# Attention and feed-forward block on eight cores: the first value weight moved to the head of the weight list, and its products ahead of the first projections

## The chip, the cores and the metric

The kernel runs on one Trainium2 chip, on all eight of its NeuronCores. Each core takes one of the eight batch rows and the full set of weights, so all cores run the same program on different data. The metric is the device time in microseconds (us) of the slowest core; lower is better.

## What is computed

Per core, for `x` of 512 tokens by 512 features, in float32:

```python
xn = layernorm(x)
q, k, v = xn @ Wq.T, xn @ Wk.T, xn @ Wv.T           # 16 heads of 128
q, k = rope(q), rope(k)
attn = softmax(causal(q @ k.T * scale))
att = (attn @ v) / 3.0 @ Wo.T
h = silu((xn @ gate_w.T) * gate_s) * ((xn @ up_w.T) * up_s)    # 1408 wide
out = x + att + (h @ down_w.T) * down_s
```

## The kernel before

**Numbers in two parts.** TensorE multiplies in the type float32r. To keep float32 accuracy the kernel splits each operand into a high part (a cast, on ScalarE, ACT in the profile) and a low part (what the cast lost: a subtraction, on VectorE, DVE, or on GpSimd, POOL). A product is then three matmuls: high by high, low by high, high by low. The reference is met by the sum of the three in PSUM.

**Units.** Every weight block of 128 x 512 is a unit, in the list `UNITS` (`unit_order`, L53): `("q", h, 0)` and `("k", h, 0)` are the query and key weights of head h; `("v", g, k)` is the value weight of head group g (four heads) for the k-th 128 input features; `("o", g, i)` is an output weight. SyncE (SP) loads them in this order into five stages (`load_unit`, L408; unit 5 goes into the mask's memory), one 256 KB DMA each. `split_w` of ACT (L738) makes the high part and `split_w` of POOL (L886) or of DVE (L945) the low part; `lo_engine` (L177) decides which of the two. `POINT` says at what point of the program a unit is split: `START`, or point A, B or C of head s.

**The start.** The normalised x goes through these steps for each of its four tiles of 128 tokens, called x0 to x3 here: load (`load_x`, L405), `statistics` and `variance` on DVE (L980, L984), variance plus epsilon and its power of -0.5 on POOL (`root`, L891), `normalise` on DVE (L988), four transposes on TensorE (`transpose_x`, L450), the high part on ACT (`split_x`, L744), the low part on DVE (`split_x`, L996). TensorE meanwhile runs matmuls on zeros (`warm_up`, L445, counts in `WARM_UPS`), first 24, then 6 and 3 between the first tiles. Queries and keys of head 0 are projected for two x tiles at a time (`first_high`, `first_low_query`, `first_low_inputs`, `first_low_key`, L463 to L484, 256 columns per matmul), the values of group 0 per x tile (`values_part`, `high_values`, `low_values`, L498 to L513, 512 columns per matmul), in banks p_y and p_v for x0 and x1.

**The order** of each engine is written out by hand: for TensorE at L653 to L675, for SP at L415 to L426, for ACT at L813 to L831, for POOL at L910 to L925, for DVE at L1090 to L1121. Each engine takes its instructions in this order, so that one that waits holds up all behind it.

**The heads.** For each head s TensorE does `scores(s)`, the projections of head s+1, `transpose_probs(s)` (after POOL's `normalise`, L898, has scaled the four blocks of probabilities), the values of the next group or an output projection, and `attend(s)`. POOL's order in a head is: normalise, the two products with the sine table, then its low parts of points A, B and C. After 16 heads come the last output projections and the feed-forward part.

Of the kernel before, what the change touches and what calls it, by code (L numbers as in the profile page):

```python
# [11 lines left out]
ALU = mybir.AluOpType  # L12
# [10 lines left out]
H = 16  # L23
# [3 lines left out]
KD = D // P  # L27
# [6 lines left out]
EPS = 1e-5  # L34
# [18 lines left out]
def unit_order():  # L53
    units = [("q", 0, 0), ("k", 0, 0)] + [("v", 0, k) for k in range(KD)]
    for g in range(G):
# [28 lines left out]

WARM_UPS = [24, 6, 3]

# [90 lines left out]
def lo_engine(u):  # L177
    point = POINT[u]
    if u <= SPARE_UNIT:
        return "pool" if u in (0, 2, 3) else "dve"  # L180
    turn = units_at(point).index(u)
    if point == START or point >= 3 * (H - 1):
        return ("pool", "dve")[turn % 2]
    return "dve" if turn == 0 and point % 3 != B else "pool"
# [51 lines left out]
def build(nc, x_dram, w_dram, ffns_dram, down_dram, const_dram, out):  # L236
    x_tiles = x_dram.rearrange("(t p) d -> t p d", p=P)
    out_tiles = out.rearrange("(t p) d -> t p d", p=P)
    with ExitStack() as ctx:
# [164 lines left out]
        def _(sp):  # L404
# [12 lines left out]
            load_unit(0)  # L417
            load_unit(1)
            load_x(2)
            load_x(3)  # L420
            load_unit(2)
            load_unit(3)
# [17 lines left out]
        def _(pe):  # L440
# [28 lines left out]
            def first_low_query(part):  # L469
                wait_unit("q", 0, 0)  # L470
                first_pass(part, 0, HI, LO)

            def first_low_inputs(part):
                pe.wait_ge(tr_lo, 2 * part + 2)
                mm = first_pass(part, 0, LO, HI, stop=True)
                if part:
                    mm.then_inc(qk_done[0], 1)
                first_pass(part, 1, LO, HI)
# [19 lines left out]
            def values_part(t, k, x_part, w_part):  # L498
                return pe.matmul(v_bank(0, t)[:], xt[:, x_part, k, t * P:(t + 1) * P], w_of(w_part, "v", 0, k),
                                 start=(k, x_part, w_part) == (0, HI, HI), stop=(k, w_part) == (KD - 1, LO))  # L500

            def high_values(t, ks):
                for k in ks:
# [5 lines left out]
            def low_values(t):  # L509
                for k in range(KD):  # L510
                    wait_unit("v", 0, k)
                    mm = values_part(t, k, HI, LO)
                mm.then_inc(v_done, 1)  # L513
# [142 lines left out]
            warm_up(1)  # L656
            transpose_x(1)
            warm_up(2)
            first_high(0)
            first_low_query(0)  # L660
            first_low_inputs(0)
            transpose_x(2)
            first_low_key(0)
            transpose_x(3)
            high_values(0, range(2))
            high_values(1, range(2))
            first_high(1)
# [69 lines left out]
        def _(act):  # L737
# [76 lines left out]
            split_units(first[0:1])  # L814
            split_x(0)
            split_x(1)
            split_units(first[1:3])
            split_x(2)
            split_units(first[3:4])
            split_x(3)  # L820
            split_units(first[4:6])
            swap_halves(0, 0)
# [6 lines left out]
            split_v(0, 2)  # L829
            split_units(first[8:])  # L830
            split_v(0, 3)  # L831
            sizes = [i for i in range(3 * J) if SIZE_ON[i] == "act"]
            first_sizes = [i for i in sizes if i < FIRST_SIZES]
            for s in range(H):
                g, t = divmod(s, HG)
                exps(s)
                if s < H - 1:
                    swap_halves(0, s + 1)
# [32 lines left out]
        def _(pool):  # L871
# [19 lines left out]
            def root(t):  # L891

                pool.wait_ge(ag, t + 1)
                nc.gpsimd.tensor_scalar(veps[:, t:t + 1], mv[:, t, 1:2], EPS, 1.0, ALU.add, ALU.mult).then_inc(ve, 1)
                pool.wait_ge(ve, t + 1)
# [17 lines left out]
            pool.wait_ge(xn_done, 2)  # L913
            split_w(first[0])
            root(2)
            root(3)
            pool.wait_ge(xn_done, TT)
            split_w(first[1])
            split_w(first[2])
# [24 lines left out]
        def _(dve):  # L944
# [39 lines left out]
            def variance(t):  # L984
                dve.wait_ge(st, t + 1)
                nc.vector.bn_aggr(mv[:, t], stats[:, t]).then_inc(ag, 1)

            def normalise(t):  # L988
# [263 lines left out]
```

## Time and profile before

| what | us |
|---|---|
| median of three runs | 332.26 |
| the runs | 331.73, 332.39, 332.26 |
| the profiled execution | 331.87 |
| its span on the slowest core, core 7 | 330.1 |
| spans of cores 0 to 7 | 329.2, 330.0, 329.9, 329.7, 330.0, 329.5, 330.0, 330.1 |

The span runs from the first to the last instruction of a core; the profiled execution's own time is 1.8 us longer. A row of the timeline gives start, duration, engine, source line, operation, output<-inputs, and in brackets how long the engine stood idle before it and what released it. PE is TensorE's matmuls, PEld its weight loads, SPq the issue of a DMA. In the chain of waits every piece is either work or "issue", and it leads back from the last instruction of the span to what it waited for.

### The profile page before, as it was taken

What the parts mean: (1) busy time and instruction counts of PE and PEld (TensorE: products, weight loads), DVE (VectorE), ACT (ScalarE), POOL (GpSimd) and SP (SyncE); (2) the same over time, 40 slices, a digit from 0 to 9 for tenths busy, and PEclk for the clock granted to TensorE, in tenths of its full rate; (3) what the DMA queues carried; (4) which work ended last, traced back from release to release, by engine and by line L of the source; (5) the groups of instructions that cost most, each with busy time, mean ns of one, the idle gap of its engine ahead of it and who ended that gap; (6) DMA issues with size and microseconds to landing.
All of it is one profiled execution on the core that took longest, in us unless ns stands there. A gap on an engine that the chain in (4) does not pass through costs nothing.

```text
span 330.1 us, 4888 instructions; the slowest of 8 cores (329.2 to 330.1 us)
## 1 busy us (share of the span) xinstructions
PE 323.5 (98%) x1639; PEld 275.3 (83%) x1639; DVE 219.4 (66%) x471; ACT 210.4 (64%) x457; POOL 173.3 (53%) x185
## 2 busy tenths in 40 slices
PE   8999999999999999999999999999999999999994
PEld 8788888888788888888888888888887878878883
DVE  4866859569666665858475656789999964661334
ACT  3567758679856564869464648698887766752220
POOL 3536655476955354496554545688977533310004
PEclk9999999999999999999999999999999999999999
DMA  7833321022640202146402020447447377100003
GB/s 173 267 71 95 99 65 38 28 64 90 166 115 12 68 0 64 34 95 158 98 0 66 6 60 28 130 118 175 134 121 178 101 179 184 32 0 2 0 1 131
DMA packets 15595, 28.41 MB, mean 86 GB/s; under 512 B 1872, under 2 KB 1872, under 8 KB 15568
## 3 DMA queue, kind: packets, MB, share of 16 engines
q1 hardware_dynamic: 15568, 28.07, 33.1%
q8 instruction: 15, 0.25, 0.3%
q14 instruction: 12, 0.10, 0.1%
HBM read 27.01 MB, written 1.05 MB: 85 GB/s over the span
## 4 chain that ended last, share of the span: by engine, by line
PE 73%; issue 12%; POOL 5%; DVE 4%; ACT 3%; DMA 1%; POOLq 0%; ACTq 0%; DVEq 0%
PE p_o L232 12%; PE p_v L232 12%; PE p_q L232 11%; PE p_k L232 11%; PE p_y L575 8%; PE p_sc L545 6%; PE p_sc L557 4%; POOL w_ring L888 2%; PE p_o L448 2%; DMA w_stage<-in_w 1%; PE p_y L232 1%; PE p_sc L539 1%; POOL probs L903 1%; ACT w_ring L742 1%; PE p_sc L232 1%
## 5 line engine op out<-in xcount | busy, mean ns | idle before, releaser
L888 POOL TENSOR_TENSOR w_ring<-w_stage,w_ring 128x512 fp32r<-128x512 f32 x60 | 76.8, 1301 | 51.6 <-ACT w_ring L742 50.2
L908 POOL TENSOR_TENSOR swap<-swap,sin 64x512 f32<-64x512 f32 x32 | 41.1, 1288 | 27.6 <-ACT swap L752 27.3
L742 ACT ACTIVATE w_ring<-w_stage 128x512 fp32r<-128x512 f32 x84 | 48.4, 628 | 9.0 <-DMA w_stage<-in_w 8.8
L903 POOL TENSOR_SCALAR probs<-probs,inv_sum 128x512 f32<-128x512 f32 (+1 forms) x64 | 37.3, 601 | 29.4 <-DVE inv_sum L1024 29.4
L762 ACT ACTIVATE probs<-probs,neg_max 128x512 f32<-128x512 f32 (+1 forms) x64 | 35.2, 553 | 26.3 <-DVE neg_max L1017 26.3
L232 PE MATMUL p_q<-xt,w_ring 128*128 128x512 f32 x204 | 49.6, 391 | 0.0
L232 PE MATMUL p_k<-xt,w_ring 128*128 128x512 f32 x204 | 49.2, 389 | 0.0
L232 PEld LDWEIGHTS p_k<-xt,w_ring 128*128 128x128 f32 x204 | 38.3, 188 | 8.0
L1017 DVE CUSTOM_DVE_ANT_0 probs<-p_sc,mask 128x512 f32<-128x512 f32 (+2 forms) x48 | 24.7, 556 | 28.8 <-PE p_sc L545 28.8
L232 PEld LDWEIGHTS p_q<-xt,w_ring 128*128 128x128 f32 x204 | 37.2, 188 | 7.2
L232 PE MATMUL p_o<-w_ring,y 128*128 128x512 f32 x156 | 38.4, 395 | 0.0
L232 PE MATMUL p_v<-w_ring,xt 128*128 128x512 f32 x144 | 36.0, 398 | 0.0
L575 PEld LDWEIGHTS p_y<-probs_t,v 128*128 128x128 f32 x192 | 30.9, 188 | 3.8 <-DVE probs_t L1038 0.6
L232 PEld LDWEIGHTS p_o<-w_ring,y 128*128 128x128 f32 x156 | 28.4, 188 | 5.4
L575 PE MATMUL p_y<-probs_t,v 128*128 128x512 f32 (+2 forms) x192 | 32.6, 318 | 0.2 <-DVE probs_t L1038 0.2
L232 PEld LDWEIGHTS p_v<-w_ring,xt 128*128 128x128 f32 x144 | 26.2, 188 | 5.0
L545 PE MATMUL p_sc<-qk 128*128 128x512 f32 (+2 forms) x144 | 28.4, 342 | 0.0
L545 PEld LDWEIGHTS p_sc<-qk 128*128 128x128 f32 x144 | 24.8, 188 | 2.9 <-DVE qk L1038 0.3
L1038 DVE TENSOR_TENSOR probs_t<-p_sc,probs_t 128x384 fp32r<-128x384 f32 (+1 forms) x48 | 27.0, 589 | 0.0
L770 ACT ACTIVATE probs_t<-p_sc 128x384 fp32r<-128x384 f32 (+1 forms) x48 | 23.5, 535 | 0.4
L947 DVE TENSOR_TENSOR w_ring<-w_stage,w_ring 128x512 fp32r<-128x512 f32 x24 | 23.3, 972 | 0.3 <-ACT w_ring L742 0.3
L1028 DVE TENSOR_TENSOR p_q<-p_q,cos 64x512 f32<-64x512 f32 x16 | 11.1, 691 | 18.4 <-ACT swap L752 18.3
(145 smaller groups left out, 513.3 us busy)
## 6 DMA issues: line engine op xcount, KB each, us to landing
w_stage<-in_w SPq DMA_DIRECT2D x96, 256.0 KB, 3.0
acc<-in_x SPq DMA_DIRECT2D x4, 256.0 KB, 4.6
out<-acc SPq DMA_DIRECT2D x4, 256.0 KB, 2.7
mask<-in_w SPq DMA_DIRECT2D x1, 256.0 KB, 8.3
down_s<-in_down_s SPq DMA_DIRECT2D x1, 256.0 KB, 3.6
cos<-in_const SPq DMA_DIRECT2D x1, 128.0 KB, 7.8
sin<-in_const SPq DMA_DIRECT2D x1, 128.0 KB, 8.0
gu_s<-in_ffns SPq DMA_DIRECT2D x1, 11.0 KB, 3.7
```

Source lines behind the costliest of these rows:

```text
L232: mm = pe.matmul(out, w(a), x(b), start=start and i == 0, stop=stop and i == len(passes) - 1)
L545: mm = pe.matmul(p_sc[bank][:, at:at + width], qk[:, 0, q_part, i * P:(i + 1) * P], qk[:, 1, k_part, 0:width], start=q_part == LO, stop=k_ ...
L575: mm = pe.matmul(p_y[:, j * P:], v[:, g % 2, v_part, j, h * DH:(h + 1) * DH], probs_t[:, p_part, cols], start=j == first and v_part == LO, ...
L742: nc.scalar.activation(w_part(u, HI), staged(u), ACT.Copy).then_inc(w_hi, 1)
L762: nc.scalar.activation(probs[:, cols], probs[:, cols], ACT.Exp, bias=neg_max[:, r:r + 1], scale=-1.0, accum_out=row_sum[:, r:r + 1]).then_ ...
L770: nc.scalar.activation(probs_t[:, HI, cols], p_sc[bank][:, 0:width], ACT.Copy).then_inc(pt_hi, 1)
L888: nc.gpsimd.tensor_tensor(w_part(u, LO), staged(u), w_part(u, HI).bitcast(F32), ALU.subtract).then_inc(w_lo["pool"], 1)
L903: nc.gpsimd.tensor_scalar(probs[:, cols], probs[:, cols], inv_sum[:, r:r + 1], 1.0, ALU.mult, ALU.mult).then_inc(prob_done, 1)
L908: nc.gpsimd.tensor_tensor(swap[0:2 * ROT, c], swap[0:2 * ROT, c], sin[:], ALU.mult).then_inc(qk_sin[c], 1)
L947: nc.vector.tensor_tensor(w_part(u, LO), staged(u), w_part(u, HI).bitcast(F32), ALU.subtract).then_inc(w_lo["dve"], 1)
L1017: nc.vector.tensor_tensor_reduce(out=probs[:, score_cols(i)], in0=p_sc[bank][:, at:at + width], in1=added, scale=-SCALE, scalar=3.0e38, op ...
L1038: nc.vector.tensor_tensor(to, bank, hi.bitcast(F32), ALU.subtract).then_inc(signal, 1)
```

## The change

`("v", 0, 0)` becomes unit 0; `("q", 0, 0)` is unit 1 and `("k", 0, 0)` unit 2. SP issues three weights instead of two before x2 and x3. TensorE multiplies the first value weight with x0 and x1 as soon as each has its high part, then its low parts, ahead of or between the first projections; the second run of warm-up matmuls is 2 long instead of 6. ACT takes its splits in a new order, and the last of the units of `START` moves behind the exponentials of head 0. Variance plus epsilon goes from POOL to DVE. And the low part of an output weight that is the first of its group and is split at a point C before the last head goes to DVE; this holds for `("o", 0, 0)`, split after head 3, and `("o", 1, 0)`, split after head 7.

```diff
 def unit_order():
-    units = [("q", 0, 0), ("k", 0, 0)] + [("v", 0, k) for k in range(KD)]
+    units = [("v", 0, 0), ("q", 0, 0), ("k", 0, 0)] + [("v", 0, k) for k in range(1, KD)]
...
-WARM_UPS = [24, 6, 3]
+WARM_UPS = [24, 2, 3]
...
     if u <= SPARE_UNIT:
-        return "pool" if u in (0, 2, 3) else "dve"
+        return "pool" if u in (0, 1, 3) else "dve"
     turn = units_at(point).index(u)
+    if point < 3 * (H - 1) and point % 3 == C and UNITS[u][0] == "o" and UNITS[u][2] == 0:
+        return "dve"
...
             load_unit(0)
             load_unit(1)
+            load_unit(2)
             load_x(2)
             load_x(3)
-            load_unit(2)
             load_unit(3)
...
+            def first_value_parts(t, x_part):
+                pe.wait_ge([tr_hi, tr_lo][x_part], t + 1)
+                pe.wait_ge(w_hi, INDEX["v", 0, 0] + 1)
+                values_part(t, 0, x_part, HI)
+
+            def first_value_low():
+                wait_unit("v", 0, 0)
+                for t in range(2):
+                    values_part(t, 0, HI, LO)
...
             def low_values(t):
-                for k in range(KD):
+                for k in range(1, KD):
...
             transpose_x(1)
+            first_value_parts(0, HI)
             warm_up(2)
+            first_value_parts(1, HI)
             first_high(0)
+            first_value_parts(0, LO)
+            first_value_parts(1, LO)
+            first_low_inputs(0)
             first_low_query(0)
-            first_low_inputs(0)
             transpose_x(2)
+            first_value_low()
             first_low_key(0)
             transpose_x(3)
-            high_values(0, range(2))
-            high_values(1, range(2))
+            high_values(0, [1])
+            high_values(1, [1])
             first_high(1)
...
             split_units(first[0:1])
             split_x(0)
+            split_units(first[1:2])
             split_x(1)
-            split_units(first[1:3])
+            split_units(first[2:4])
             split_x(2)
-            split_units(first[3:4])
+            split_units(first[4:5])
             split_x(3)
-            split_units(first[4:6])
+            split_units(first[5:6])
...
-            split_units(first[8:])
+            split_units(first[8:-1])
             split_v(0, 3)
...
                 exps(s)
+                if s == 0:
+                    split_units(first[-1:])
...
             def root(t):
 
-                pool.wait_ge(ag, t + 1)
-                nc.gpsimd.tensor_scalar(veps[:, t:t + 1], mv[:, t, 1:2], EPS, 1.0, ALU.add, ALU.mult).then_inc(ve, 1)
                 pool.wait_ge(ve, t + 1)
...
             root(1)
             pool.wait_ge(xn_done, 2)
             split_w(first[0])
+            split_w(first[1])
             root(2)
             root(3)
             pool.wait_ge(xn_done, TT)
-            split_w(first[1])
             split_w(first[2])
...
             def variance(t):
                 dve.wait_ge(st, t + 1)
                 nc.vector.bn_aggr(mv[:, t], stats[:, t]).then_inc(ag, 1)
+                dve.wait_ge(ag, t + 1)
+                nc.vector.tensor_scalar(veps[:, t:t + 1], mv[:, t, 1:2], EPS, None, ALU.add).then_inc(ve, 1)
```

TensorE at the start, before, from the last warm-up matmuls (p_o<-y) on. The transposes write p_sc and p_o, the projections p_q and p_k, the value products p_y (x0) and p_v (x1):

```order
L448 MATMUL p_o<-y 128x256 x3
L459 MATMUL p_q<-xt,w_ring 128x256 x4
L459 MATMUL p_k<-xt,w_ring 128x256 x4
L459 MATMUL p_q<-xt,w_ring 128x256 x8
L459 MATMUL p_k<-xt,w_ring 128x256 x4
L453 MATMUL p_sc<-ident,probs 128x128 x4
L459 MATMUL p_k<-xt,w_ring 128x256 x4
L453 MATMUL p_o<-ident,probs 128x128 x4
L499 MATMUL p_y<-w_ring,xt 128x512 x4
L499 MATMUL p_v<-w_ring,xt 128x512 x4
L459 MATMUL p_q<-xt,w_ring 128x256 x4
```

The same engine in the changed kernel, its rows with the changed kernel's line numbers, from behind the first high products of the query and key of x0 and x1 to the transposes of x3 and what follows them. Ahead of these rows stand two single value matmuls with high parts alone (x0's and x1's) on either side of the 3 warm-up matmuls:

```order
L501 MATMUL p_y<-w_ring,xt 128x512
L501 MATMUL p_v<-w_ring,xt 128x512
L461 MATMUL p_q<-xt,w_ring 128x256 x4
L461 MATMUL p_k<-xt,w_ring 128x256 x4
L461 MATMUL p_q<-xt,w_ring 128x256 x4
L455 MATMUL p_sc<-ident,probs 128x128 x4
L501 MATMUL p_y<-w_ring,xt 128x512
L501 MATMUL p_v<-w_ring,xt 128x512
L461 MATMUL p_k<-xt,w_ring 128x256 x4
L455 MATMUL p_o<-ident,probs 128x128 x4
L501 MATMUL p_y<-w_ring,xt 128x512 x2
L501 MATMUL p_v<-w_ring,xt 128x512 x2
```

Six of the value matmuls stand ahead of the transposes of x3, two of them ahead of these rows, and the run behind the transposes is four long instead of eight.

ACT at the start, before and then changed, from the first weight to the first swap of the rotary step. Rows with w_ring are high parts of weights, rows with xt those of x tiles:

```order
L742 ACTIVATE w_ring<-w_stage 128x512
L746 ACTIVATE xt<-p_sc 128x4x128 x2
L742 ACTIVATE w_ring<-w_stage 128x512 x2
L746 ACTIVATE xt<-p_sc 128x4x128
L742 ACTIVATE w_ring<-w_stage 128x512
L746 ACTIVATE xt<-p_o 128x4x128
L742 ACTIVATE w_ring<-w_stage 128x512
L742 ACTIVATE w_ring<-mask 128x512
```

```order
L759 ACTIVATE w_ring<-w_stage 128x512
L763 ACTIVATE xt<-p_sc 128x4x128
L759 ACTIVATE w_ring<-w_stage 128x512
L763 ACTIVATE xt<-p_sc 128x4x128
L759 ACTIVATE w_ring<-w_stage 128x512 x2
L763 ACTIVATE xt<-p_sc 128x4x128
L759 ACTIVATE w_ring<-w_stage 128x512
L763 ACTIVATE xt<-p_o 128x4x128
L759 ACTIVATE w_ring<-mask 128x512
```

The high part of x1 now stands behind that of the query weight, that of x2 behind those of the key weight and the second value weight, and that of x3 behind that of the third value weight.

POOL between heads 3 and 4, before (first fence) and changed (second); the rows with w_ring are low parts of weights, those with probs the normalisation of head 4:

```order
L908 TENSOR_TENSOR swap<-swap,sin 64x512 x2
L888 TENSOR_TENSOR w_ring<-w_stage,w_ring 128x512 x5
L903 TENSOR_SCALAR probs<-probs,inv_sum 128x512
L903 TENSOR_SCALAR probs<-probs,inv_sum 128x384
L903 TENSOR_SCALAR probs<-probs,inv_sum 128x256
```

```order
L926 TENSOR_TENSOR swap<-swap,sin 64x512 x2
L908 TENSOR_TENSOR w_ring<-w_stage,w_ring 128x512 x4
L921 TENSOR_SCALAR probs<-probs,inv_sum 128x512
L921 TENSOR_SCALAR probs<-probs,inv_sum 128x384
L921 TENSOR_SCALAR probs<-probs,inv_sum 128x256
```

One low part fewer stands ahead of the normalisation; it is DVE's now.

## Rows read from the trace of the kernel before

**Rows 1.** Page: busy time by engine, and one group of its list.

```profile
PE 323.5 (98%) x1639; PEld 275.3 (83%) x1639; DVE 219.4 (66%) x471; ACT 210.4 (64%) x457; POOL 173.3 (53%) x185
...
L903 POOL TENSOR_SCALAR probs<-probs,inv_sum 128x512 f32<-128x512 f32 (+1 forms) x64 | 37.3, 601 | 29.4 <-DVE inv_sum L1024 29.4
```

**Rows 2.** Timeline, PE weight loads, core 7: start us, us, engine line op, tiles.

```profile
79.67 1.65 PEld L545 LDWEIGHTS p_sc<-qk 128*128 128x128 f32 x9
...
87.42 1.07 PEld L557 LDWEIGHTS p_sc<-ident,probs 128*128 128x128 f32 x10 [0.62 <-POOL probs L903]
...
95.77 1.74 PEld L545 LDWEIGHTS p_sc<-qk 128*128 128x128 f32 x9
...
111.54 0.64 PEld L545 LDWEIGHTS p_sc<-qk 128*128 128x128 f32 x3
```

**Rows 3.** Chain of waits, core 7, first 17 us: start us, us, what.

```profile
9.73 0.61 DVE stats L982
...
10.90 0.56 POOL rstd L896
...
11.49 0.56 DVE probs L993
...
12.09 0.66 PE p_sc L453 x4
...
13.43 0.44 PE p_o L453 x4
13.86 1.05 PE p_y L499 x4
14.91 0.92 PE p_v L499 x4
15.83 0.47 PE p_q L459 x4
```

**Rows 4.** Landings of x3 and the first value weight, core 7, tile view by DMA.

```profile
L406 SPq DMA_DIRECT2D acc<-in_x x1: 429/429/429, 3.1 to 3.1; - x1
...
DMA to landing us min/median/max: 7.1/7.1/7.1
...
L413 SPq DMA_DIRECT2D w_stage<-in_w x1: 429/429/429, 3.6 to 3.6; - x1
...
DMA to landing us min/median/max: 6.9/6.9/6.9
```

**Rows 5.** Landing of the third value weight, core 6, tile view of its DMA.

```profile
L413 SPq DMA_DIRECT2D w_stage<-in_w x1: 738/738/738, 4.6 to 4.6; - x1
...
DMA to landing us min/median/max: 10.6/10.6/10.6
```

**Rows 6.** Timeline, core 7, steps of the start.

```profile
8.40 0.60 ACT L746 ACTIVATE xt<-p_sc 128x512 fp32r<-128x512 f32 x1 [0.55 <-PE p_sc L453]
...
9.05 0.74 PE L459 MATMUL p_q<-xt,w_ring 128*128 128x256 f32 x4 [0.32 <-ACT xt L746]
...
10.46 0.66 DVE L982 BATCH_NORM_STATS2 stats<-acc 128x6 f32<-128x512 f32 x1
...
11.95 0.68 DVE L947 TENSOR_TENSOR w_ring<-w_stage,w_ring 128x512 fp32r<-128x512 f32 x1
```

**Rows 7.** Timeline, core 7, around the transposes of head 4.

```profile
79.31 5.05 POOL L888 TENSOR_TENSOR w_ring<-w_stage,w_ring 128x512 fp32r<-128x512 f32 x4 [1.25 <-ACT w_ring L742]
...
83.13 0.17 DVE L1024 RECIPROCAL inv_sum<-row_sum 128x2 f32<-128x2 f32 x1 [0.36 <-ACT probs L762]
...
84.33 3.04 POOL L903 TENSOR_SCALAR probs<-probs,inv_sum 128x512 f32<-128x512 f32 x4
```

**Rows 8.** Timeline, core 2, first head: the landing, the transposes that waited.

```profile
29.71 0.63 ACT L742 ACTIVATE w_ring<-w_stage 128x512 fp32r<-128x512 f32 x1 [2.22 <-DMA w_stage<-in_w]
...
35.49 0.64 PEld L557 LDWEIGHTS p_sc<-ident,probs 128*128 128x128 f32 x6 [0.65 <-POOL probs L903]
```

**Rows 9.** Windows: core 1 at the start. Columns us, busy by engine, PEclk, DMA.

```profile
6.00:8.00 2.00, 1.22 (x11) 1.21 (x11) 1.16 (x3) 1.19 (x2) 0.96 (x3) 1.00 1.04 238
```

More of the change, by code:

```diff
@@ L470, in first_low_query @@
                 wait_unit("q", 0, 0)
-                first_pass(part, 0, HI, LO)
+                first_pass(part, 0, HI, LO, stop=part == 0)
             def first_low_inputs(part):
                 pe.wait_ge(tr_lo, 2 * part + 2)
-                mm = first_pass(part, 0, LO, HI, stop=True)
+                mm = first_pass(part, 0, LO, HI, stop=part == 1)
                 if part:
```

## The prediction

> **What bounds the kernel now.** I read the page first: the matmuls of TensorE cover 98% of the span, and no other engine is over two thirds [rows 1]. So the time is TensorE's own work plus the few places where it waits, and the views that matter are those that show these places. There are two that the change touches.
>
> The first is in the timeline of the weight loads at head 4. Two heads with the same work, from scores to scores, take 95.77 - 79.67 = 16.10 us and 111.54 - 95.77 = 15.77 us; the first holds the one wait for POOL's probabilities, 0.62 us on the weight loads [rows 2]. The wait costs 16.10 - 15.77 = 0.33 us.
>
> The second is the start. In the chain of waits the path leaves TensorE between its early products and the transposes of x2: it runs over DVE's statistics (9.73), POOL's power (10.90) and DVE's normalisation (11.49) to the transposes at 12.09. From there to the first products of x2 and x3 at 15.83 it is TensorE's own, except that the first four value matmuls take 1.05 us where the next four take 0.92 [rows 3]. The first product of all starts at 9.05, after 0.32 us of waiting for ACT's high part of x1 [rows 6]. From 15.83 on, TensorE goes on without a wait of note up to the heads.
>
> **What each part costs, on core 7.** Prices: a value matmul 0.92 / 4 = 0.23 us, four projection matmuls 0.47, four transposes 0.44 [rows 3]; bn_stats 0.66, a subtraction of a weight on DVE 0.68 [rows 6]; a small DVE operation 0.17 [rows 7].
>
> *The loads.* Six loads stand between the same two points; I take it that a place in the queue keeps its landing time. x2 then has x3's old place, 3.1 + 7.1 = 10.2 us, and x3 has that of the first value weight, 3.6 + 6.9 = 10.5 us [rows 4].
>
> *The path of x2 and x3.* The variance step on DVE saves POOL's operation and its signal but adds 0.17 us and a wait on DVE's own result; its shortest price on the path is 0, its longest 0.2 per tile. bn_stats of x2 can start at 10.24, ends at 10.92, aggregate and veps end at 11.35 and POOL's power at 11.98 (0.56 of work behind 0.08 of signal). DVE does the statistics of x3 meanwhile, to 12.35, so x2 is normalised at 12.27 instead of 11.49. Its transposes come at 12.89 instead of 12.09, 0.8 later. The low part of the key weight ends at 13.42 and x3 is normalised at 13.88; both are ready before TensorE asks for them.
>
> *TensorE.* From 12.89: transposes 0.48, two value matmuls 0.46, four key matmuls 0.48, transposes of x3 0.44, four value matmuls 0.92. The first products of x2 and x3 start at 15.67 instead of 15.83, a gain of 0.16. Six value matmuls have gone ahead of the transposes of x3 but only four were taken out between there and 15.83; the other two come out of the run behind, 2 x 0.23 = 0.46. The start gives 0.62 us in all. Its ends: if TensorE never waits after 9.05, the same list (five value matmuls, then 24 projection matmuls, 8 transposes and four value matmuls: 1.15 + 2.82 + 0.88 + 0.92, and some 0.1 where they change over) ends at 14.9, and the gain is 0.93 + 0.46 = 1.4. If x2's lateness comes through twice, once more on ACT, it is 0. I take 0.62, since landings and durations are those of the nearest rows.
>
> *The warm-ups.* Four fewer remove work that delays the transposes of x1 today. But in the new order ACT does the query weight's high part between x0 and x1, so x1's high part stays at 8.40 to 9.00 [rows 6]: gain 0. If the query weight is late on a core, up to 0.4 us is lost ahead of 9.05, inside the ends above.
>
> *Head 4.* POOL does four low parts without a break from 79.31 to 84.36, only then the four blocks of probabilities to 87.37, while the first sums were there at 83.13 + 0.17 = 83.30 [rows 7]. With three low parts POOL is free at 83.1 and starts at 83.34. Four blocks take 4 x 0.60 = 2.4 us by their mean [rows 1] and 3.04 beside one of DVE's subtractions [rows 7]; beside two, 3.04 + (3.04 - 2.40) = 3.7 us at worst, which ends at 87.0, and 85.7 at best. TensorE without its wait asks at 87.42 - 0.62 = 86.80. Its worst leaves 0.25 of the wait, so the gain lies between 0.33 and 0.33 - 0.25 = 0.08. I take 0.31, near the upper end, because before the change 0.62 of waiting cost only 0.33, so a small remainder is hidden. DVE's added 0.68 us goes into its idle time before the next cosine product. In the list of who waited for whom, the weight loads of core 7 wait for POOL's probabilities once only, at head 4, so at head 8 `("o", 1, 0)` brings and costs nothing; if that cover failed it would cost one subtraction, 0.7 us.
>
> *The last unit of the start behind the exponentials.* On core 7 the transposes of head 0 don't wait. On core 2 ACT stood 2.22 us before a landing, and the transposes then 0.65 us [rows 8]; cores 2 and 4 show this. The slowest core has no part in it: 0 in the sum, and a cover against a late landing.
>
> **Sum.** 0.62 + 0.31 = 0.93 us. The profiled execution took 331.87 and becomes 330.94; the median of the runs lies 0.39 above it, so the forecast is 332.26 - 0.93 = **331.3 us**. A difference of 0.2%, 0.66 us, is about what a measurement of this kernel can tell from none, so the limit is 331.6.
>
> **Rivals.**
>
> *Nothing waits any more.* If x2 and x3 land before DVE is done with the low part of x1 (9.73 [rows 3]), the whole 1.4 of the start is gained: 332.26 - 1.4 - 0.31 = 330.55. For it: other cores may have the places in the queue earlier than core 7. Against it: the slowest core counts. Chance 0.20.
>
> *The x tiles bound the start.* The lateness of x2 goes on through ACT's longer queue and the start gains nothing: 332.26 - 0.31 = 331.95. For it: x2 is now one place later and x3 too, and two cores of eight suffice to bring it into each run. Chance 0.27.
>
> *A late weight holds the x tiles, the slower side.* On ACT the high part of x3 now stands behind that of the third value weight. It comes at landing + 0.63 (a high part [rows 8]) + 0.60 (x3's, as that of x1 [rows 6]), so the first products of x2 and x3 start about 1.2 us after that landing. On core 6 it landed at 4.6 + 10.6 = 15.2 us [rows 5], which makes 16.4. The kernel is slower than before once this start is later than 15.83 + 0.46 + 0.31 = 16.6, that is for a landing after 15.4, and 0.2% slower for one after 16.1. A landing at 16.5 gives 332.26 + 1.1 = 333.4. For it: one core of eight is 0.2 us short of the first point. Against it: no core reaches it. Chance 0.07.
>
> *TensorE's clock.* The start has 4 warm-up matmuls less, and a wait before x2's transposes. On core 1 TensorE was busy 1.22 of 2 us between 6 and 8, and the granted clock stayed at 1.00 there, which is the level of 2.4 GHz [rows 9]. If the thinner start let it fall to 1.2 GHz until the first products of x2 and x3, the list of 5.9 us above would take twice that: 331.3 + 5.9 = 337.2. The Trainium skill, TensorE: Matmul & The Clock Gate, section "Part 1: The HAM clock gate", says that the throttled clock is the default and that only activity releases it, so by that page fewer warm-ups speak for this rival; the row on core 1 speaks against it, and the measurement decides. Chance 0.03.
>
> **How the numbers follow.** The forecast (start gains 0.4 to 0.9, so 331.0 to 331.55) has 0.43, nothing waits 0.20, x tiles bound 0.27, late weight 0.07, clock 0.03. Faster by over 0.2% are the first two: 0.63. Within 0.2% is the third: 0.27. Slower are the last two: 0.10. The range goes from 330.6 (nothing waits) to 332.3 (x tiles bound and no gain at head 4) and leaves out the last two and the edges of the others.
>
> **What would show it.** In the changed kernel's trace: DVE's statistics of x2 start when it lands, near 10.2, not at 9.65; x2's transposes near 12.9, with TensorE idle before them; the first products of x2 and x3 near 15.7 and scores of head 0 near 26.8 instead of 27.4; the wait for POOL at head 4 gone, and scores to scores there 15.8 us; clock at 1.00 throughout the start. I am wrong if those first products are later than 16.0 on the typical core, if the low parts on DVE push POOL's fourth block of head 4 beyond 86.8, or if time comes back in a head that had no wait.

## The result, and the profile after

| | before | changed |
|---|---|---|
| median of 8 runs each, us | 332.28 (331.73 to 332.43) | 331.24 (330.60 to 331.82) |
| profiled execution | 331.87 | 331.14 |
| spans of cores 0 to 7 | see above | 328.8, 328.9, 329.4, 328.5, 328.7, 328.5, 328.3, 329.2 |

The ratio is 0.9970, with a 95% interval of 0.9956 to 0.9984: faster by 1.04 us or 0.30%, where 331.3 was forecast.

The shares on the page stay as they were [rows 1]. The page of the changed kernel, busy time by engine:

```profile
PE 322.7 (98%) x1635; PEld 275.1 (84%) x1635; DVE 222.2 (67%) x477; ACT 210.2 (64%) x457; POOL 171.1 (52%) x179
```

So the gain must be in waits again. The timeline of core 7 of the changed kernel, the steps of the start (columns as in [rows 6]; `xt` are the parts of x tiles, `w_ring` those of weights, `p_y` and `p_v` the value sums of x0 and x1):

```profile
7.69 0.63 ACT L759 ACTIVATE w_ring<-w_stage 128x512 fp32r<-128x512 f32 x1 [5.60 <-DMA w_stage<-in_w]
...
9.23 0.59 ACT L763 ACTIVATE xt<-p_sc 128x512 fp32r<-128x512 f32 x1
...
9.85 0.69 DVE L1019 TENSOR_TENSOR xt<-p_sc,xt 128x512 fp32r<-128x512 f32 x1 [0.32 <-ACT xt L763]
...
9.87 0.50 PE L501 MATMUL p_v<-w_ring,xt 128*128 128x512 f32 x1 [0.16 <-ACT xt L763]
9.97 0.66 PEld L461 LDWEIGHTS p_q<-xt,w_ring 128*128 128x128 f32 x4
...
10.46 0.69 DVE L1000 BATCH_NORM_STATS2 stats<-acc 128x6 f32<-128x512 f32 x1
...
12.49 0.55 DVE L1013 TENSOR_SCALAR probs<-acc,mv,rstd 128x512 f32<-128x512 f32 x1
...
13.09 0.66 PE L455 MATMUL p_sc<-ident,probs 128*128 128x128 f32 x4
...
15.80 0.53 PEld L461 LDWEIGHTS p_q<-xt,w_ring 128*128 128x128 f32 x4 [0.20 <-ACT xt L763]
```

The transposes of x2 at 13.09 carry no wait. The windows of the same core say the same from the other side (columns as in [rows 9]):

```profile
8.00:10.00 2.00, 1.22 (x8) 0.74 (x6) 0.84 (x2) 2.00 (x5) 1.53 (x2) 1.00 1.03 320
10.00:12.00 2.00, 2.00 (x15) 1.87 (x16) 1.93 (x5) 0.34 (x1) 1.37 (x2) 1.00 0.77 257
12.00:14.00 2.00, 2.00 (x17) 1.88 (x16) 1.93 (x6) 0.85 (x2) 0.99 (x2) 1.00 1.04 212
14.00:16.00 2.00, 2.00 (x14) 1.68 (x14) 1.01 (x3) 1.75 (x4) 1.30 (x1) 1.00 1.01 248
```

From 10 to 16 us TensorE is busy 6.00 of 6.00 us at a granted clock of 1.00. Its waiting is all ahead of 10 us. Core 2 was the slowest of this execution; its chain of waits (columns as in [rows 3]) leads from the first value weight over ACT's casts of x0, the query weight and x1 to TensorE, and then stays on TensorE:

```profile
7.42 0.63 ACT w_ring L759
...
9.06 0.49 ACT xt L763
...
9.60 0.51 PE p_v L501
...
15.77 0.50 PE p_q L461 x4
```

Head 4 on core 7 of the changed kernel, weight loads, from scores to scores, as in [rows 2]:

```profile
79.45 1.65 PEld L557 LDWEIGHTS p_sc<-qk 128*128 128x128 f32 x9
...
86.62 1.24 PEld L569 LDWEIGHTS p_sc<-ident,probs 128*128 128x128 f32 x10
...
95.11 1.75 PEld L557 LDWEIGHTS p_sc<-qk 128*128 128x128 f32 x9
...
110.87 1.26 PEld L557 LDWEIGHTS p_sc<-qk 128*128 128x128 f32 x6
```

and POOL beside it, as in [rows 7]:

```profile
79.09 3.81 POOL L908 TENSOR_TENSOR w_ring<-w_stage,w_ring 128x512 fp32r<-128x512 f32 x3 [1.25 <-ACT w_ring L759]
83.17 3.00 POOL L921 TENSOR_SCALAR probs<-probs,inv_sum 128x512 f32<-128x512 f32 x4 [0.28 <-DVE inv_sum L1044]
```

Three low parts instead of four, the probabilities 3.72 us behind the scores, and no wait on the weight loads. The head takes 95.11 - 79.45 = 15.66 us instead of 16.10.

The same points on all eight cores (means, us; up to head 4 each is the start of a weight load in the timeline):

| | before | changed | difference |
|---|---|---|---|
| first projection | 9.11 | 9.42 | +0.31 |
| from there to the first projection of x2 and x3 | 6.50 | 5.93 | -0.57 |
| from there to the scores of head 0 | 11.97 | 11.39 | -0.58 |
| so: scores of head 0 at | 27.58 | 26.74 | -0.84 |
| head 0 (13.6 before on cores 2 and 4 alone) | 13.25 | 13.14 | -0.11 |
| head 4 | 16.08 | 15.66 | -0.42 |
| from TensorE's last work to the last instruction | 4.18 | 4.45 | +0.27 |
| last instruction at | 329.81 | 328.80 | -1.01 |

The second row is the telling one. The same 40 matmuls (24 of projections, 8 transposes, 8 of values) stand between its two points before and after, so it shows waiting. On six of eight cores it is 5.82 to 5.93 us now, whenever the first projection starts (core 7: 9.97 to 15.80; core 1: 9.36 to 15.29). Before, it was 6.38 to 6.52 on seven cores. The list that was priced at 5.85 us "if TensorE never waits" also holds x1's first value product, which stands ahead of the first projection; from that product on the six cores take 5.93 to 6.04 us.

On the other two cores a wait is left. On core 3 (6.25 us) the statistics of x3 waited for its landing, the normalisation of x2 stands behind them on DVE, and TensorE waited for it. On core 5 (6.14 us) ACT waited for the third value weight, and TensorE for the high part of x3 behind it:

```profile
11.01 0.69 DVE L1000 BATCH_NORM_STATS2 stats<-acc 128x6 f32<-128x512 f32 x1 [0.32 <-DMA acc<-in_x]
...
12.64 0.42 PEld L455 LDWEIGHTS p_sc<-ident,probs 128*128 128x128 f32 x4 [0.49 <-DVE probs L1013]
```

```profile
14.00 0.63 ACT L759 ACTIVATE w_ring<-w_stage 128x512 fp32r<-128x512 f32 x1 [0.56 <-DMA w_stage<-in_w]
...
15.17 0.53 PEld L461 LDWEIGHTS p_q<-xt,w_ring 128*128 128x128 f32 x4 [0.51 <-ACT xt L763]
```

A weight load can start well ahead of its matmul (on core 7 before, 15.45 and 15.67 for the first products of x2 and x3). By the starts of the matmuls themselves the first three parts are +0.54, -0.97 and -0.41 us, with the same sum of -0.84.

On two of the three chips that the experiments below ran on, the granted clock stood below 1.00 in much of the run (means of 0.94 to 0.97 on all cores of the first, 0.98 on cores 0 to 3 of the second, where the kernel before took 345.54 and 336.84 us), though in the first 16 us on cores 2 and 6 of one kernel only, so of these two groups starts, waits and cores at 1.00 are read and not the times.

### The profile page after: what moved, and what is told of

Its sections match the earlier page's. It is cut to its first block, busy times and chain, and to the rows that moved or that the text cites. A ratio compares the mean times of both kernels' runs of the same rounds, so it can differ in the third digit from the quotient of the medians.

```text
span 329.4 us, 4884 instructions; the slowest of 8 cores (328.3 to 329.4 us)
## 1 busy us (share of the span) xinstructions
PE 322.7 (98%) x1635; PEld 275.1 (84%) x1635; DVE 222.2 (67%) x477; ACT 210.2 (64%) x457; POOL 171.1 (52%) x179
## 3 DMA queue, kind: packets, MB, share of 16 engines
HBM read 27.01 MB, written 1.05 MB: 85 GB/s over the span
## 4 chain that ended last, share of the span: by engine, by line
PE 83%; issue 11%; DMA 2%; POOL 2%; ACT 1%; POOLq 0%; SPq 0%; DVE 0%; ACTq 0%; DVEq 0%
PE p_v L234 14%; PE p_q L234 14%; PE p_k L234 14%; PE p_o L234 13%; PE p_y L587 9%; PE p_sc L557 8%; PE p_sc L569 5%; DMA w_stage<-in_w 2%; PE p_sc L551 1%; PE p_y L234 1%; PE p_v L501 1%; PE p_sc L234 1%; PE p_q L461 1%; PE p_k L461 1%; POOL w_ring L908 1%
## 5 line engine op out<-in xcount | busy, mean ns | idle before, releaser
L908 POOL TENSOR_TENSOR w_ring<-w_stage,w_ring 128x512 fp32r<-128x512 f32 x58 | 74.3, 1300 | 52.5 <-ACT w_ring L759 51.8
L965 DVE TENSOR_TENSOR w_ring<-w_stage,w_ring 128x512 fp32r<-128x512 f32 x26 | 25.7, 999 | 0.3 <-ACT w_ring L759 0.3
```

The costliest lines, as they stand in the source:

```text
L908: nc.gpsimd.tensor_tensor(w_part(u, LO), staged(u), w_part(u, HI).bitcast(F32), ALU.subtract).then_inc(w_lo["pool"], 1)
L965: nc.vector.tensor_tensor(w_part(u, LO), staged(u), w_part(u, HI).bitcast(F32), ALU.subtract).then_inc(w_lo["dve"], 1)
```

## The experiments

Three groups ran on three chips, each beside the kernel before. The changed kernel itself ran beside the third group only. Of the second group cores 4 to 7 stayed at a granted clock of 0.99 to 1.00.

Beside medians I use one quieter measure, the **core median**: the median of the eight spans of an execution, then the median over all executions. It is not moved by one late core.

### First group: what sets the start

**TensorE takes the first value weight's products late.** All else is the changed kernel. This parts the early products from the new order of loads and casts.

```diff
-            first_value_parts(0, HI)
             warm_up(2)
-            first_value_parts(1, HI)
             first_high(0)
-            first_value_parts(0, LO)
-            first_value_parts(1, LO)
...
-            first_value_low()
...
-            high_values(0, [1])
-            high_values(1, [1])
+            high_values(0, range(2))
+            high_values(1, range(2))
...
-                for k in range(1, KD):
+                for k in range(KD):
```

> The changed kernel, but TensorE takes all products of the first value weight at the old place, behind the transposes of x3; loads, casts and warm-ups stay changed. Mine (the gain of the start is the early value products, which fill the wait for x1 and for x2): six value matmuls come back behind the transposes of x3, two of them in the later run; scores of head 0 start 26.74 + 6 x 0.23 = 28.1 us on the mean of the cores at most, less what TensorE now waits in front of x2's transposes, at least 27.6; head 4 stays at 15.66. Time 332.0 to 332.6. Rival A (the gain comes from the new order of loads and casts and the shorter warm-up, the value products only fill): scores start at 26.7 to 27.0, time about 331.3.

Measured: 346.14 us against 345.54 of before, both at lowered clocks, so the time settles nothing. Scores of head 0 on cores 4 to 7, at a granted clock of 0.99 to 1.00 up to there, at 27.54, 27.52, 27.47 and 27.58, where the changed kernel has them at 26.56 to 27.19. The whole gain of the start goes with these products.

**x2 and x3 ahead of the key weight.**

```diff
-            load_unit(2)
             load_x(2)
             load_x(3)
+            load_unit(2)
```

> The changed kernel, but x2 and x3 are loaded ahead of the key weight, behind the query weight. Mine (after the change DVE's statistics of x2 start when DVE is free on the typical core, at 9.5 to 9.8, and only on cores 2, 4 and 7 when x2 lands, at 10.1 to 10.5): on these three cores up to 0.6 us is won there, but the key weight lands one to two places later, 9.5 to 10.5 instead of 8.2 to 9.4, and its high part holds the first key products, which stood at 10.3. Scores of head 0 start within 0.3 of 26.74 on the mean, later rather than earlier; time 331.2 to 331.7. Rival B (the landing of x2 bounds the start): scores start 0.3 to 0.6 earlier and the time falls to 330.8.

Measured: 345.36 us, at lowered clocks again. x2 is normalised at 11.76 in the mean (12.00 in the changed kernel), but its transposes come only at 13.92, the first products of x2 and x3 at 16.73 and the scores at 28.48. These three hold falls of the clock (cores 2 and 6 at the start, others behind 16 us). On the six other cores the transposes come at 13.41 and the first products at 16.17, each 0.8 us behind the changed kernel, and on cores 4, 5 and 7, at 1.00 up to 28 us, the scores at 27.78, 27.65 and 27.17 against 26.88, 26.56 and 27.19. I had expected 0.3 at most. The timeline of PE, core 4 of this kernel:

```profile
9.32 0.64 PE L461 MATMUL p_q<-xt,w_ring 128*128 128x256 f32 x4
11.27 0.74 PE L461 MATMUL p_k<-xt,w_ring 128*128 128x256 f32 x4 [1.30 <-ACT w_ring L759]
```

The first key product stands ahead of the transposes in TensorE's order, so an earlier x2 is worthless while the key weight is late: the place in the queue is worth more to the key weight. Nor is x2's landing the bound in either kernel. Its statistics wait for no landing on any core and start 1.23 us behind x1's cast in both means; the 0.24 us at the normalisation are mostly x1's cast, which came 0.17 us earlier here. In the changed kernel x2 had landed at 9.6, 9.5 and 10.0 on cores 2, 4 and 7, and its statistics started at 10.19, 10.14 and 10.46, so the reason given for these cores in the expectation was wrong as well.

**The output weight's low part back on POOL (changed kernel), and on DVE alone (kernel before).**

```diff
-    if point < 3 * (H - 1) and point % 3 == C and UNITS[u][0] == "o" and UNITS[u][2] == 0:
-        return "dve"
```

> The changed kernel with the low parts of the output weights (0, 0) and (1, 0) back on POOL. Mine: head 4 takes 16.08 us again instead of 15.66, with the wait of TensorE for POOL's probabilities of about 0.6 on the weight loads; head 8 unchanged at 15.76; start unchanged at 26.7. Time 0.42 above the changed kernel, 331.6 to 331.7. Rival C (the wait at head 4 goes with the earlier start, since POOL's work is then spread in another way): head 4 stays at 15.66 and the time at 331.2.

The second takes the kernel before and adds only these two lines:

```diff
+    if point < 3 * (H - 1) and point % 3 == C and UNITS[u][0] == "o" and UNITS[u][2] == 0:
+        return "dve"
```

> The kernel before with only the two output weights' low parts on DVE. Mine: head 4 15.66 instead of 16.08, start unchanged at 27.6, heads of cores 2 and 4 with their wait at head 0; time 332.3 - 0.42 = 331.9. Rival C: head 4 stays at 16.08, time 332.3.

Measured: 344.81 and 344.46 us. With the low part on POOL the weight loads at head 4 waited 0.35 us on core 2 and 0.36 on core 5, but not on core 0; with it on DVE, on none of the three. But with TensorE at a lower clock head 4 took 17.0 us in the mean in both, so the time says nothing. The first of the two was repeated below; the kernel before with this edit alone was not.

### Second group: smaller parts of the start

Here the core median of cores 4 to 7 is 329.55 us for the kernel before.

**Variance plus epsilon back on POOL.**

```diff
+                pool.wait_ge(ag, t + 1)
+                nc.gpsimd.tensor_scalar(veps[:, t:t + 1], mv[:, t, 1:2], EPS, 1.0, ALU.add, ALU.mult).then_inc(ve, 1)
...
-                dve.wait_ge(ag, t + 1)
-                nc.vector.tensor_scalar(veps[:, t:t + 1], mv[:, t, 1:2], EPS, None, ALU.add).then_inc(ve, 1)
```

> The changed kernel with variance plus epsilon back on POOL. Mine: the path of x2 loses 0.1 at most either way, since a DVE operation of 0.15 us and its wait take the place of a POOL operation of 0.19 and a signal: DVE's statistics of x3 start 0.2 earlier, the power of x2 starts 0.1 later, x2 is normalised within 0.1 of 12.00 on the mean of the cores. Scores of head 0 within 0.1 of 26.74; time 331.1 to 331.4. Rival D (the move of the variance step is the gain of the start): scores 0.3 or more later, time 331.6 or more.

**Six warm-up matmuls again.** `WARM_UPS = [24, 6, 3]`.

> The changed kernel with 6 instead of 2 warm-up matmuls ahead of the transposes of x1. Mine: the transposes of x1 end 4 x 0.13 = 0.4 later at most, at about 8.4, and since ACT casts the query weight between x0 and x1 until 9.0, the first projection moves by 0 to 0.3; scores of head 0 0 to 0.3 later than 26.74; clock 1.00 either way. Time 331.2 to 331.5. Rival E (fewer warm-ups cost clock): the granted clock in the first 16 us rises and the time falls.

**ACT casts x2 ahead of the next weight, and x3 too.**

```diff
-            split_units(first[2:4])
+            split_units(first[2:3])
             split_x(2)
-            split_units(first[4:5])
+            split_units(first[3:4])
             split_x(3)
-            split_units(first[5:6])
+            split_units(first[4:6])
```

> The changed kernel, with ACT's cast of x2 ahead of that of the second value weight and that of x3 ahead of the third. Mine: a late landing of the third value weight no longer holds x3; on the typical core the first products of x2 and x3 stay at 15.35, because the second value weight's products stand ahead of them and wait for its cast, now 0.6 later, at about 14.6; on cores with a late landing (after 13.5) they come up to 0.3 earlier. Scores of head 0 within 0.1 of 26.74 on the mean, maximum 0.1 to 0.3 lower; time 331.0 to 331.3. Rival F (ACT's order bounds the start): mean 0.3 earlier, time 330.8.

**The last unit's cast back ahead of the exponentials of head 0.**

```diff
-            split_units(first[8:-1])
+            split_units(first[8:])
...
-                if s == 0:
-                    split_units(first[-1:])
```

> The changed kernel with the last weight cast of the start back ahead of the exponentials of head 0. Mine: exponentials of head 0 wait for its landing again; head 0 takes 13.14 on most cores and 13.3 to 13.7 on those where the landing is late (two of eight before); as the time is that of the slowest core, 0 to 0.4 more: 331.2 to 331.6. Rival G (the cover does nothing): head 0 at 13.14 on all cores.

| | us (before 336.84) | x2 normalised | first x2, x3 products | scores of head 0, cores 4 to 7 | core median, cores 4 to 7 |
|---|---|---|---|---|---|
| variance step on POOL | 336.32 | 11.61 | 15.07 | 26.33, 26.79, 26.36, 26.28 | 328.55 |
| six warm-ups | 336.03 | 11.88 | 15.19 | 26.57, 26.50, 26.93, 26.64 | 328.57 |
| ACT: x ahead of weights | 336.02 | 12.00 | 15.31 | 26.78, 27.02, 26.67, 26.96 | 328.55 |
| last cast ahead | 335.85 | 11.93 | 15.25 | 26.63, 26.74, 26.80, 26.16 | 328.75 |

None of the four moves the end by what a run can tell: they stand within 0.2 us of each other and 0.8 to 1.0 below the kernel before. The changed kernel stood 1.05 below it on the third chip (below). The warm-ups and ACT's order do nothing, as forecast. With the variance step on POOL, x2 is normalised 0.3 us earlier than in its neighbours, more than I had expected, yet the core median is no better. The last cast ahead of the exponentials lengthens head 0 on cores 4 to 7 to 13.15, 13.49, 13.51 and 13.38 us from 13.14: the move is a cover, worth up to 0.4 us on a core where the weight is late.

### Third group: the same questions on an undisturbed chip

**The changed kernel again** (no edit), **the values late, the low part on POOL, and the variance step on POOL** (edits as above), beside 25 runs of the kernel before.

> The changed kernel itself, unchanged, as the mark for the three kernels of this group on one chip. Both theories: head 4 at 15.66 us on undisturbed cores, scores of head 0 at 26.4 to 27.2, about 1.0 us (0.3%) below the kernel before.

> Early products of the first value weight put back behind the transposes of x3, all else as changed. Mine: its scores of head 0 started at 27.5 on the cores with full clock in the first run, so 0.8 is lost; time 0.8 to 0.9 above the changed kernel and within 0.3 of the kernel before. Rival A (new order of loads and casts is the gain): equal to the changed kernel.

> Low parts of the output weights (0, 0) and (1, 0) back on POOL, all else as changed. Mine: head 4 at 16.08 instead of 15.66 on undisturbed cores, with TensorE waiting for POOL's probabilities; time 0.4 above the changed kernel. Rival C: head 4 at 15.66 and the time equal.

> Variance plus epsilon back on POOL, all else as changed; the candidate for a better version. In its first run x2 was normalised at 11.61 on the mean of the cores instead of 12.00, and the first products of x2 and x3 started at 15.07 instead of 15.35. Mine now: 0.2 to 0.3 below the changed kernel in scores of head 0, and 0.1 to 0.3 in time. Rival: the first run's difference is the scatter of the landings, and start and time equal those of the changed kernel.

| | median us (range, runs) | ratio, 95% | scores of head 0, mean | head 4 | core median |
|---|---|---|---|---|---|
| before | 332.08 (331.65 to 334.40, 25) | | | | 329.65 |
| changed | 331.47 (330.76 to 333.08, 7) | 0.9981, 0.9964 to 0.9998 | 26.65 | 15.66 | 328.60 |
| values late | 332.25 (331.69 to 334.68, 13) | 1.0003, 0.9993 to 1.0013 | 28.06 | 15.66 | 329.55 |
| low part on POOL | 331.49 (330.82 to 333.86, 12) | 0.9974, 0.9960 to 0.9989 | 26.89 | 16.08 | 328.90 |
| variance step on POOL | 330.82 (330.57 to 331.41, 5) | 0.9965, 0.9952 to 0.9978 | 26.37 | 15.66 | 328.40 |

Two of the means of the scores hold one core with a late first weight and a lowered clock: without core 0 it is 27.66 with the values late, and without core 3 26.48 with the low part on POOL.

*Values late.* Without the early products the core median is 0.95 us above the changed kernel's. Not all of this is the start: this kernel keeps head 4 at 15.66 and yet is only 0.10 below the kernel before. In the profiled execution TensorE's last work ends at 325.11 us in the mean without core 0 (325.63 before), but the last instruction stands 4.69 us behind it instead of 4.18. In the timeline of core 7 of this kernel the wait stands where it stood before the change:

```profile
10.84 0.64 PE L461 MATMUL p_q<-xt,w_ring 128*128 128x256 f32 x4
...
12.21 0.66 PE L455 MATMUL p_sc<-ident,probs 128*128 128x128 f32 x4 [0.73 <-DVE probs L1008]
```

TensorE has run out of work and waits 0.73 us for x2 to be normalised. The early value products are the work that fills this hole. The first projection to the first product of x2 and x3 takes 6.57 us in the mean here (6.50 without core 0), 5.89 in the changed kernel beside it.

*Low part on POOL.* The weight loads of core 7 of this kernel show the old wait:

```profile
79.31 1.65 PEld L555 LDWEIGHTS p_sc<-qk 128*128 128x128 f32 x9
87.06 1.07 PEld L567 LDWEIGHTS p_sc<-ident,probs 128*128 128x128 f32 x10 [0.61 <-POOL probs L919]
95.39 1.74 PEld L555 LDWEIGHTS p_sc<-qk 128*128 128x128 f32 x9
```

and POOL the four low parts, 78.94 to 84.01, ahead of the probabilities:

```profile
78.94 5.07 POOL L906 TENSOR_TENSOR w_ring<-w_stage,w_ring 128x512 fp32r<-128x512 f32 x4 [1.26 <-ACT w_ring L757]
83.97 3.04 POOL L919 TENSOR_SCALAR probs<-probs,inv_sum 128x512 f32<-128x512 f32 x4
```

Head 4 is 16.07 or 16.08 us on all eight cores against 15.66, and the weight loads wait 0.61 or 0.62 us on all eight. Head 8, where the other output weight stands, takes 15.76 us before, changed and here (cores 0, 2 and 7), so that one brings and costs nothing. The medians differ by 0.02 us only; the core median shows 0.30 of the 0.42. So the mechanism is shown in the trace on every core, while its worth in the time of the slowest core is below the scatter of these runs.

*Variance step on POOL.* This was the best version measured: 1.26 us below before, 0.65 below the changed kernel, whose interval it overlaps. But it started with a head start that the edit doesn't explain: the first projection stands at 9.14 against 9.37. Its distance to the first products of x2 and x3 is 5.73 to 5.76 us on four cores instead of 5.82 to 5.84 on seven cores of the changed kernel: some 0.08 us belong to the edit. Core 7 of this kernel shows the small step on POOL and what hangs on it:

```profile
10.31 0.19 POOL L914 TENSOR_SCALAR veps<-mv 128x1 f32<-128x1 f32 x1 [0.43 <-DVE mv L1006]
...
10.58 0.55 POOL L916 TENSOR_TENSOR rstd<-veps,half 128x1 f32<-128x1 f32 x1
...
11.17 0.55 DVE L1013 TENSOR_SCALAR probs<-acc,mv,rstd 128x512 f32<-128x512 f32 x1 [0.15 <-POOL rstd L916]
```

From statistics to normalisation x2 takes 11.17 - 9.32 = 1.85 us, against 12.49 - 10.46 = 2.03 in the changed kernel, because DVE doesn't do this step for x2 and x3 ahead of the normalisation. TensorE passes on less than half of these 0.18 us. Whether the rest of the 0.65 is this edit or the scatter of landings stays open; in the second group this kernel's core median was that of its neighbours.

## Why the prediction was right, and where it was not

The direction, the two places and the time were right; the start's gain was composed otherwise than I had worked it out. On core 7, whose rows the sum was made of, the start gave only 0.22 us (scores at 27.19 instead of 27.41), as its first weight was cast at 7.69 instead of 5.21; the 0.84 is the mean of the cores.

*The path of x2 (right in length, wrong in start).* I priced it at 2.03 us from statistics to normalisation (10.24 to 12.27) and it took 2.03. But I let it start with the landing of x2, near 10.2. It landed at 10.0 on core 7 and at 9.1 to 9.6 on the others, and on no core did the statistics wait for it; they stand behind DVE's low part of x1, on core 7 at 10.46 and on five cores at 9.5 to 9.9. This is the step that failed: "a place in the queue keeps its landing time" was read off one core, and the landing was made the bound of a step that x1's path through ACT and DVE sets.

*TensorE (wrong, too low).* I forecast a wait before x2's transposes, and a gain of 0.16 up to the first products of x2 and x3. On six of the eight cores there was hardly any wait: the stretch took 5.93 us instead of 6.50 in the mean, and with x1's value product it was close to the never-waiting list on those six (5.93 to 6.04 against 5.85). That is the mechanism of the rival "nothing waits".

*The first projection (wrong, too high).* I gave x1's high part no delay. The first projection came 0.31 us later. 0.10 of it is x1's first value product, now ahead of it (from x1's cast to the projection 0.75 us instead of 0.65); the other 0.21 is ACT's cast of x1 itself, 8.67 instead of 8.46 in the mean. ACT cast the first weight at 6.85 in the mean, before at 6.40, and on five cores x0's cast followed straight behind that. Since this point moved between executions (6.65 in the changed kernel's second profile), I can't say what of the 0.21 belongs to the change. This loss is 0.31 of the 0.55 us by which the rival's 1.4 us of start were missed. Another 0.16 is a misreading: 15.83 is a start of the chain of waits, and the same matmul starts at 15.67 in the timeline.

*The two matmuls fewer in the run behind (right).* 0.46 forecast, 0.41 measured by the starts of the matmuls. The table's 0.58 comes from its weight loads: on core 7 those of the first products of x2 and x3 ran 0.22 us ahead of the matmuls before (15.45 and 15.67) and 0.07 now (15.80 and 15.87). In all the start gave 0.84 where I had 0.62: -0.31 + 0.57 + 0.58.

*Head 4 (right, mis-sized).* Priced at 0.31 with 0.33 as the most; measured 0.42 to 0.44. The upper bound was drawn from head 5 as "the same work", 15.77 us. Head 5 still takes 15.76 in the changed kernel (95.11 to 110.87), while head 4 without its wait takes 15.66. The neighbour was 0.1 us longer by itself. The four blocks took 3.00 us beside two subtractions of DVE, not up to 3.7; what grew was DVE's subtraction behind them, 1.77 us instead of 0.71 beside POOL's sine product, and TensorE didn't wait for it. The probabilities began 3.72 us behind the scores (3.67 forecast) and the weight loads came 7.17 behind them (7.13 forecast).

*Warm-ups, ACT's order, the last cast: 0.* Right by the second group; the last cast is a cover, and shortened head 0 on cores 2 and 4 by 0.45 us in the profiled executions, off the slowest core.

*What was given back.* Start, head 0 and head 4 give 0.84 + 0.11 + 0.42 = 1.37 in the mean. 0.27 went between TensorE's last work and the last instruction, and 0.11 in the last part of TensorE's work (80.09 instead of 79.98 us; core 0 alone 80.74). The former varied between 4.16 and 4.70 us in kernels with the same end, so no part of the change is seen in it. The near hit of 331.3 owes something to this: two terms were too low by 0.22 and 0.11, and the ends took 0.38 back.

*The rivals.* "The x tiles bound the start" falls, as no statistics of x2 in the changed kernel waited for a landing (in three of the kernels of the experiments one core of eight did, for 0.16 to 0.30 us); on core 3 x3's landing cost some 0.4 us of the start. "A late third value weight" came true in small on core 5, where the first products of x2 and x3 waited 0.51 us at 15.17, some 0.3 us more than the 0.20 on core 7, where the cast of x3 waited for TensorE's transposes and not for a landing. Neither came near the 16.6 us that would have made the kernel slower. TensorE's clock stayed at 1.00 on core 7 of the changed kernel, and did fall in others, as told below.

## What to carry to other kernels

An engine at 98% can still be sped up by moving work that is already on its list into a wait near the start: ask which operands are ready earliest, and load those first. Before a landing, a cast or a small step on another engine is made the bound, follow the path back on all cores and add up the bound engine's own list next to it; where both come out within 0.1 us, shortening either alone gives little (here 0.18 us less on x2's path gave some 0.08). And a head that serves as the yardstick for one with a wait has to be shown to be equal without the wait.

## What the runs showed of the hardware

**The clock rival exists, on single cores.** After long waits at the start TensorE fell to its lower level on four cores of these runs. In the kernel with the low part on POOL, on core 3, the first weight was late. Timeline:

```profile
8.95 0.63 ACT L757 ACTIVATE w_ring<-w_stage 128x512 fp32r<-128x512 f32 x1 [6.86 <-DMA w_stage<-in_w]
...
10.11 0.50 PE L499 MATMUL p_y<-w_ring,xt 128*128 128x512 f32 x1 [2.10 <-ACT xt L761]
...
11.71 1.05 PE L459 MATMUL p_q<-xt,w_ring 128*128 128x256 f32 x4
...
14.78 0.64 PE L459 MATMUL p_k<-xt,w_ring 128*128 128x256 f32 x4
```

and its windows:

```profile
6.00:9.00 3.00, 1.52 (x10) 1.11 (x10) 0.85 (x2) 0.05 (x1) 0.71 (x1) 1.00 1.02 310
9.00:11.40 2.40, 1.14 (x5) 0.89 (x6) 0.99 (x2) 2.40 (x5) 1.68 (x2) 0.90 0.99 299
11.40:15.40 4.00, 4.00 (x21) 3.71 (x22) 3.80 (x10) 0.81 (x2) 2.20 (x3) 0.63 0.89 214
15.40:20.00 4.60, 4.60 (x36) 4.24 (x35) 2.30 (x4) 2.23 (x4) 1.28 (x1) 1.00 0.47 126
```

Four projection matmuls take 1.05 us at 1.2 GHz and 0.64 at 2.4, and the level falls after the 2.10 us of idling and comes back while TensorE is busy without a break. The scores of head 0 stand at 29.80 here and at 26.10 to 26.74 on the other seven cores, and this core set the time of that execution, 333.86. The same fall showed on core 0 with the values late (0.63 from 12 to 16 us, after a wait of 3.80, scores at 30.87), and on cores 2 and 6 with the x tiles ahead of the key weight, here core 6:

```profile
8.00:11.60 3.60, 1.81 (x9) 1.33 (x9) 3.10 (x7) 1.66 (x4) 2.76 (x3) 1.00 1.02 332
11.60:15.60 4.00, 3.96 (x18) 3.77 (x19) 1.70 (x4) 0.63 (x1) 2.09 (x2) 0.57 0.92 238
```

That core had waited 1.59 us for the key weight, and core 2 1.93; core 4 of the same kernel waited 1.30 and kept 1.00. The Trainium skill, TensorE: Matmul & The Clock Gate, section "Part 1: The HAM clock gate", has the throttled clock as the default that activity releases; these rows agree. I gave this rival 3%, as a fate of the whole kernel; the runs show it on a core whose first weight is late, with the early value products and without them. On core 3 above the scores are 3.3 us later than in the mean of the others: 2.1 of it stands ahead of the first projection (the late weight), and the stretch up to the first products of x2 and x3 took 7.12 us instead of 5.92, so the lower clock cost 1.2.

**A dip with TensorE fully busy.** In the second profile of the changed kernel, cores 6 and 7 took 13.78 and 13.83 us for head 0 instead of 13.14. Windows of core 7:

```profile
26.00:31.00 5.00, 5.00 (x26) 4.32 (x25) 3.20 (x13) 3.98 (x12) 3.36 (x3) 1.00 0.56 157
31.00:35.00 4.00, 4.00 (x18) 3.31 (x17) 3.02 (x6) 1.79 (x4) 3.60 (x5) 0.82 0.42 117
35.00:40.00 5.00, 5.00 (x28) 4.37 (x27) 4.20 (x8) 4.57 (x10) 1.29 (x1) 0.97 0.22 67
```

TensorE waits for nothing here and still gets 0.82. It cost these cores 0.64 and 0.69 us, more than half of what this change gives. In the kernel with the low part on POOL the same two cores of the same chip had it again (0.81 and 0.82 from 31 to 35 us, head 0 at 13.80 and 13.81), and cores 4 and 5 of the same die kept 1.00 both times; what sets it off the traces don't show.

**Landings scatter more than the terms of this sum.** ACT's cast of the first weight, which waits for its landing, started between 5.2 and 7.7 us on the cores of the two profiled executions, at 8.95 on the core above, and at 9.68 on core 0 with the values late, in the same place of the same queue.
